# Layer 1's quantization without its clips, and layer 3's conditional product in fp32 with two batches in the array's halves

## The diff under test

In layer 1 the four clips go: of the weights (two operations), of the first product's activations (one of three passes), and of the hidden blocks (one of the passes of each of 64 blocks); what waited for a clip now waits for the operation before it. In layer 3 the second conditional product reads plain fp32: each batch has its own matmul of 64 weight columns and 256 data columns, and the two batches of a pair write the two halves of the output's partitions in turn. The hidden block is written once by ScalarE, its high and low parts and VectorE's low parts of the own matrices are gone, and GpSimd copies the own matrices as fp32 into two sets of columns, one for even and one for odd pairs.

```diff
@@ layer 1: weights
-            act.wait_ge(sem.w1_clip, 1)
+            act.wait_ge(sem.win_m, 1)
             nc.scalar.activation(m.stq[:], m.st[:], ACT.Identity, bias=m.nmagic[:]).then_inc(sem.win_q, 1)
...
-            def clip(done, t):
-                dve.wait_ge(done, 1)
-                nc.vector.tensor_scalar(t[:], t[:], MAGIC + 127.0, MAGIC - 128.0, ALU.min, ALU.max).then_inc(sem.w1_clip, 1)
...
@@ layer 1: quantize
-                    dve.wait_ge(sem.q_dve, 4 * c + h + 1)
-                    nc.vector.tensor_scalar(t, t, MAGIC + 32767.0, MAGIC - 32768.0, ALU.min, ALU.max).then_inc(sem.q_dve, 1)
-                for h in range(KD):
-                    i = 2 * c + h
-                    t = m.qt[:, c % 2, h]
-                    dve.wait_ge(sem.q_dve, 4 * c + h + 3)
+                    dve.wait_ge(sem.q_dve, 2 * c + h + 1)
                     nc.vector.tensor_scalar(t, t, MAGIC, None, ALU.subtract).then_inc(sem.q_int, 1)
@@ layer 1: output stage, VectorE
-            def clip(c, k):
+            def scaled(c, k):
                 t = c * KF1 + k
                 if k % 2:
                     dve.wait_ge(sem.g_round_odd, c * (KF1 // 2) + k // 2 + 1)
                 else:
                     dve.wait_ge(sem.g_round, c * (KF1 // 2) + k // 2 + 1)
-                nc.vector.tensor_scalar(m.hid[:, t], m.hid[:, t], MAGIC + 32767.0, MAGIC - 32768.0, ALU.min, ALU.max)\
-                  .then_inc(sem.g_clip, 1)
+                nc.vector.tensor_scalar(m.hid[:, t], m.hid[:, t], MAGIC, s1[:, WOUT_A][:, k:k + 1], ALU.subtract, ALU.mult)\
+                  .then_inc(sem.g_scaled, 1)
...
-                    if rep < NC - 1 or k < KF1 - 1:
-                        clip(c + (k + 1) // KF1, (k + 1) % KF1)
-                    dve.wait_ge(sem.g_clip, t + 1)
-                    nc.vector.tensor_scalar(m.hid[:, t], m.hid[:, t], MAGIC, s1[:, WOUT_A][:, k:k + 1], ALU.subtract, ALU.mult)\
-                      .then_inc(sem.g_scaled, 1)
+                    scaled(c, k)
@@ layer 3: TensorE
-                pe.wait_ge(sem.we_low, c * BPC + 2 * q + 2)
+                pe.wait_ge(sem.we_placed, c * BPC + 2 * q + 2)
                 for k in range(KF1):
                     if q == 0:
-                        pe.wait_ge(sem.h3a_low, c * KF1 + k + 1)
-                    last = products(nc, ps_e[:, q % 2, 0:PAIRED], [h[:, k, ts(q, P)] for h in (m.h3aH, m.h3aL)],
-                                    [w[:, k, columns(q)] for w in w2], k == 0, k == KF1 - 1)
+                        pe.wait_ge(sem.h3a_act, c * KF1 + k + 1)
+                    for b in (2 * q, 2 * q + 1):
+                        last = nc.tensor.matmul(ps_e[ts(b % 2, SEQ), q % 2, 0:D], m.h3a[:, k, ts(b, SEQ)], w2[q % 2][:, k, columns(b)],
+                                                start=k == 0, stop=k == KF1 - 1)
                 last.then_inc(sem.e_mm, 1)
@@ layer 3: ScalarE
-                        nc.scalar.activation(m.h3aH[:, j], ps_h[:, j % 4], ACT.Gelu, bias=bias(m, "c3_b1", j))
-                        nc.scalar.activation(ps_h[:, j % 4], ps_h[:, j % 4], ACT.Gelu, bias=bias(m, "c3_b1", j))\
-                          .then_inc(sem.h3a_act, 1)
+                        nc.scalar.activation(m.h3a[:, j], ps_h[:, j % 4], ACT.Gelu, bias=bias(m, "c3_b1", j)).then_inc(sem.h3a_act, 1)
...
-                        nc.scalar.copy(m.ye[:, q % 2, 0:SHARED], ps_e[:, q % 2, common:common + SHARED])
-                        nc.scalar.copy(m.ye[0:SEQ, q % 2, SHARED:D], ps_e[0:SEQ, q % 2, own:own + PART])
-                        nc.scalar.copy(m.ye[SEQ:P, q % 2, SHARED:D], ps_e[SEQ:P, q % 2, own + PART:own + 2 * PART]).then_inc(sem.ye_act, 1)
+                        nc.scalar.copy(m.ye[0:SEQ, q % 2, 0:SHARED], ps_e[0:SEQ, q % 2, PART:D])
+                        nc.scalar.copy(m.ye[0:SEQ, q % 2, SHARED:D], ps_e[0:SEQ, q % 2, 0:PART])
+                        nc.scalar.copy(m.ye[SEQ:P, q % 2], ps_e[SEQ:P, q % 2, 0:D]).then_inc(sem.ye_act, 1)
@@ layer 3: VectorE (split_we and its calls go)
-                    for j in range(KF1):
-                        dve.wait_ge(sem.h3a_act, c * KF1 + j + 1)
-                        nc.vector.tensor_tensor(m.h3aL[:, j], ps_h[:, j % 4], m.h3aH[:, j].bitcast(F32), ALU.subtract)\
-                          .then_inc(sem.h3a_low, 1)
-                        if j < 2:
-                            split_we(c, rep, j)
@@ layer 3: GpSimd
-                pool.tensor_copy(m.w2H[:, :, part(b)], m.we[:, ds(e, 1)].rearrange("p e k o -> p (e k) o")).then_inc(sem.we_high, 1)
+                pool.tensor_copy(w2[b // 2 % 2][:, :, part(b)], m.we[:, ds(e, 1)].rearrange("p e k o -> p (e k) o")).then_inc(sem.we_placed, 1)
```

More of the change, by code:

```diff
@@ L744, in _ @@
             body(4, 4)
-            act.wait_ge(sem.w1_clip, 2)
+            act.wait_ge(sem.wout_m, 1)
             nc.scalar.activation(m.w_out[:], m.st2[:], ACT.Identity, bias=m.nmagic[:]).then_inc(sem.wout_q, 1)
@@ L797, in _ @@
             body(1, 1)
-            clip(sem.win_m, m.st)
             body(2, 2)
-            clip(sem.wout_m, m.st2)
             segments(dve, [3, NC], body)
@@ L1023, in _ @@
             odd(0, 1)
-            clip(0, 0)
             segments(dve, [0, 1, NC - 1, NC], body)
@@ L1308, in layer3_shared, with columns @@
     W = m.work
[L1310 to L1315, removed]
+    SHARED, PAIRED = D - PART, D + PART
+    COMMON = slice(PART, D)
+    def columns(b):
+        return slice(0, D) if b % 2 == 0 else slice(PART, PAIRED)
     def part(b):
[L1319 to L1322, removed]
+        return slice(0, PART) if b % 2 == 0 else slice(D, PAIRED)
+    for name, shape, at in (("x3H", [2, KD, CH], 112), ("x3L", [2, KD, CH], 120),
                             ("zH", [KD, CH], 132), ("zL", [KD, CH], 136), ("shH", [KS, CH], 140), ("shL", [KS, CH], 148)):
         place(nc, m, name, [P] + shape, F32R, W + at * KB)
+    for i in range(2):
+        place(nc, m, f"w2F{i}", [P, KF1, PAIRED], F32, W + 10 * i * KB)
+    place(nc, m, "h3a", [P, KF1, CH], F32, W + 80 * KB)
     place(nc, m, "we", [P, NE, KF1, PART], F32, W + 28 * KB)
@@ L1350, in layer3_shared @@
     expert_memory(nc, m)
-    w1, w2, sw1, sw2 = (m.c3w1H, m.c3w1L), (m.w2H, m.w2L), (m.sw1H, m.sw1L), (m.sw2H, m.sw2L)
+    w2 = (m.w2F0, m.w2F1)
+    w1, sw1, sw2 = (m.c3w1H, m.c3w1L), (m.sw1H, m.sw1L), (m.sw2H, m.sw2L)
     CUTS = [0, 1, 2, 3, NC - 1, NC, NC + 1]
@@ L1398, in body @@
                             if rep == 1:
-                                pe.wait_ge(sem.h3a_low, KF1)
+                                pe.wait_ge(sem.h3a_act, KF1)
                             elif rep >= 2 and j >= 2:
@@ L1406, in body @@
                         else:
-                            pe.wait_ge(sem.h3a_low, c * KF1 + j - 3)
+                            pe.wait_ge(sem.h3a_act, c * KF1 + j - 3)
                         for k in range(KD):
@@ L1452, in hidden @@
                     if main:
-                        pe.wait_ge(sem.h3a_low, c * KF1 + j + 5)
+                        pe.wait_ge(sem.h3a_act, c * KF1 + j + 5)
                     for k in range(KD):
@@ L1486, in batches @@
                 if rep == 0 and q < 2:
-                    pe.wait_ge(sem.raw_low, 1)
-                pe.wait_ge(sem.we_low, c * BPC + 2 * q + 2)
+                    pe.wait_ge((sem.raw_placed, sem.raw_odd)[q], 1)
+                pe.wait_ge(sem.we_placed, c * BPC + 2 * q + 2)
                 for k in range(KF1):
                     if q == 0:
-                        pe.wait_ge(sem.h3a_low, c * KF1 + k + 1)
-                    last = products(nc, ps_e[:, q % 2, 0:PAIRED], [h[:, k, ts(q, P)] for h in (m.h3aH, m.h3aL)],
-                                    [w[:, k, columns(q)] for w in w2], k == 0, k == KF1 - 1)
+                        pe.wait_ge(sem.h3a_act, c * KF1 + k + 1)
+                    for b in (2 * q, 2 * q + 1):
+                        last = nc.tensor.matmul(ps_e[ts(b % 2, SEQ), q % 2, 0:D], m.h3a[:, k, ts(b, SEQ)], w2[q % 2][:, k, columns(b)],
+                                                start=k == 0, stop=k == KF1 - 1)
                 last.then_inc(sem.e_mm, 1)
@@ L1561, in body @@
                             act.wait_ge(sem.t3_mm, c * PAIRS + q - 1)
-                        common, own = ((2 * PART, 0), (0, SHARED))[q % 2]
-                        nc.scalar.copy(m.ye[:, q % 2, 0:SHARED], ps_e[:, q % 2, common:common + SHARED])
-                        nc.scalar.copy(m.ye[0:SEQ, q % 2, SHARED:D], ps_e[0:SEQ, q % 2, own:own + PART])
-                        nc.scalar.copy(m.ye[SEQ:P, q % 2, SHARED:D], ps_e[SEQ:P, q % 2, own + PART:own + 2 * PART]).then_inc(sem.ye_act, 1)
+                        nc.scalar.copy(m.ye[0:SEQ, q % 2, 0:SHARED], ps_e[0:SEQ, q % 2, PART:D])
+                        nc.scalar.copy(m.ye[0:SEQ, q % 2, SHARED:D], ps_e[0:SEQ, q % 2, 0:PART])
+                        nc.scalar.copy(m.ye[SEQ:P, q % 2], ps_e[SEQ:P, q % 2, 0:D]).then_inc(sem.ye_act, 1)
                         if rep >= 2 and q == 0:
```

(24 more changed lines are left out.)

## What the kernel has to compute

```python
# layer 1, feed-forward: fake quantization of weights (8 bit) and of activations (16 bit)
def quantize_w8_per(w, axis):
    amax = jnp.clip(jnp.max(jnp.abs(w), axis=axis, keepdims=True), 1e-08, None)
    scale = 127.0 / amax
    w_q = jnp.clip(jnp.round(w * scale), -128.0, 127.0) / scale
def quantize_a16(x):
    amax = jnp.clip(jnp.max(jnp.abs(x)), 1e-08, None)
    scale = 32767.0 / amax
    x_q = jnp.clip(jnp.round(x * scale), -32768.0, 32767.0) / scale
hidden = jax.nn.gelu(quantize_a16(x) @ W_in_sim + b_in, approximate=False)   # 256 -> 1024
out = quantize_a16(hidden) @ W_out_sim + b_out                               # 1024 -> 256

# layer 3, conditional part: HID 1024, shared output 192, own output of each batch's expert 64
h = jax.nn.gelu(jnp.einsum('bni,ih->bnh', x, W1) + b1, approximate=False)
shared_x = jnp.einsum('bnh,ho->bno', h, W2) + b2
expert_x = jnp.einsum('bnh,bhp->bnp', h, We[indices]) + be[indices][:, None, :]
return jnp.concatenate([shared_x, expert_x], axis=-1)
```

## Baseline

| what | value |
|---|---|
| median of 3 runs | 1450.44 us (1450.12 to 1452.72) |
| the profiled execution | 1444.53 us |
| span of its profile | 1442.8 us |
| TensorE matmul (PE) busy | 1199.1 us (83%) |
| TensorE weight load (PEld) busy | 911.5 us (63%) |
| VectorE (DVE) busy | 894.9 us (62%) |
| ScalarE (ACT) busy | 735.3 us (51%) |
| GpSimd (POOL) busy | 461.9 us (32%) |
| the core's granted TensorE clock, mean | 0.927 |

### One profiled run, no edit

The page is one execution under the profiler, slowest core; times in us unless marked ns, Lnnn a source line. Parts: engine busy times, 40 slices in busy tenths (PEclk is TensorE's granted clock), DMA queues, the critical chain, the costliest instruction groups (busy, mean ns, idle before and its releaser), DMA issues. The chain is left out here.

```text
span 1442.8 us, 22524 instructions
## 1 busy us (share of the span) xinstructions
PE 1199.1 (83%) x6327; PEld 911.5 (63%) x6328; DVE 894.9 (62%) x1695; ACT 735.3 (51%) x1448; POOL 461.9 (32%) x406
## 2 busy tenths in 40 slices
PE   3689997455967664899999699999999849999995
PEld 2543332122434442687888588888888748999995
DVE  2425447797989992544343565665665649777773
ACT  1324443564965451354353355444656249777773
POOL 2200000684336664300000213333223255555554
PEclk9999999686987876999999899999999969999998
DMA  5000000100001003313210400111003976555543
GB/s 197 1 0 1 0 1 1 58 0 0 0 16 43 0 0 111 123 59 90 85 58 0 81 1 30 45 45 44 32 11 103 233 275 153 89 88 83 87 72 40
DMA packets 79345, 85.06 MB, mean 59 GB/s; under 512 B 15404, under 2 KB 72228, under 8 KB 79140
## 3 DMA queue, kind: packets, MB, share of 16 engines
q1 hardware_dynamic: 56610, 52.08, 12.7%
q0 software_dynamic: 16608, 27.08, 9.4%
q10 hardware_dynamic: 6050, 4.99, 1.1%
HBM read 52.79 MB, written 31.33 MB: 58 GB/s over the span
## 5 line engine op out<-in xcount | busy, mean ns | idle before, releaser
L1914 POOL DMA_INDIRECT out<-eo,zw x78 | 134.0, 1718 | 116.1 <-DMA out<-eo,zw 96.3
L74 PE MATMUL ex_h<-zxH,w1c 128*128 128x256 f32 x624 | 123.7, 291 | 4.3 <-DVE w1c L2031 2.8
L74 PE MATMUL ex_o<-ewHL,exH 128*128 x624 | 114.0, 283 | 0.0
L74 PEld LDWEIGHTS ex_h<-zxH,w1c 128*128 128x128 f32 x624 | 101.4, 194 | 6.1 <-DVE w1c L2031 4.2
L1040 PE MATMUL l_o<-gH,w_out 128*128 128x512 f32 x128 | 68.4, 534 | 42.5 <-POOL gL L976 26.5
L1151 ACT ACTIVATE h2H__5181<-l_h,biases 128x512 fp32r<-128x512 f32 x64 | 44.1, 689 | 111.1 <-PE l_h L74 106.7
L1828 POOL CAST w2H<-we 128x512 fp32r x64 | 40.9, 660 | 181.3 <-PE l_e L74 174.7
L74 PEld LDWEIGHTS ex_o<-ewHL,exH 128*128 128x128 f32 x624 | 97.3, 192 | 0.0
L416 PE MATMUL l_h<-Y,cnw 128*128 128x512 f32 x192 | 89.4, 609 | 4.1 <-PEq L303 4.1
L74 PE MATMUL ex_h<-zxL,w1c 128*128 128x256 f32 x312 | 89.1, 286 | 0.0
L74 PE MATMUL ex_o<-ewHL,exL 128*128 x312 | 88.4, 283 | 0.0
(11 more groups left out here) (327 smaller groups left out, 3518.7 us busy)
## 6 DMA issues: line engine op xcount, KB each, us to landing
cw<-in_c_w SPq DMA_DIRECT2D x64, 256.0 KB, 3.0
zr<-z_rows SPq DMA_DIRECT2D x78, 129.0 KB, 2.1
z_rows<-pad SPq DMA_DIRECT2D x32, 258.0 KB, 5.6
ew<-in_ew POOLq DMA_DIRECT2D x12, 512.0 KB, 9.3
X<-in_xT SPq DMA_DIRECT2D x8, 512.0 KB, 11.3
out<-xt ACTq DMA_DIRECT2D x8, 512.0 KB, 3.3
cw<-in_c_wT SPq DMA_DIRECT2D x8, 256.0 KB, 7.2
raw_w<-in_f_w SPq DMA_DIRECT2D x2, 1024.0 KB, 6.3
```

What stands on the lines that cost most here:

```text
L74: last = nc.tensor.matmul(out, weights[a], data[b], start=start and n == 0, stop=stop and n == len(PARTS) - 1)
L1914: pool.indirect_dma_start(out, bass.IndirectOffsetOnAxis(ap=m.zw[:, t // 2 % KEPT, t % 2, 1:2].bitcast(I32), axis=0), m.eo[:, t % RING], N ...
```

## Expected

VectorE was taken to bound layer 1's output stage and TensorE layer 3's shared phase. Layer 3's 57 plus 8 less about 15 us gave 50, layer 1's 28 plus 5 made 83 us: 1367 us, 8 times in 10 between 1342 and 1392.

## On the chip

The kernel now needs 2.7% less time.

| kernel | median, us | runs | ratio to before (95% interval) |
|---|---|---|---|
| before | 1450.28 (1449.84 to 1452.72) | 4 | 1 |
| the change | 1411.21 (1409.84 to 1414.47) | 4 | 0.9731 (0.9710 to 0.9751) |

The change is 39.1 us faster. 83 us were forecast, and the range of 1342 to 1392 us does not hold the time.

What follows compares the result with a forecast made beforehand.

Steps and rivals of the forecast that it cites:

- 16 matmuls of 0.108 us for a pair, so 1.8 us less a pair and 57 us in all: Layer 3's shared phase: a pair's 16 fp32 matmuls take 1.7 us against 3.5 us; 57 us less over 32 pairs.
- The deduction of 15 us in layer 3: Layer 3: about 15 us taken off for the routing's chain, GpSimd's scatter and the last scatter's padding DMA, then later than TensorE.
- The 8 us for TensorE's waits in layer 3: Layer 3: some 8 us gained as TensorE's waits on VectorE's low parts end.
- Layer 1 at 28 us for the output stage and 5 us ahead of it: Layer 1: two thirds of the hidden blocks' clip time gained, 28 us, plus 5 us for clips of weights and first activations.
- the limiting engine: Layer 1's output stage: VectorE, busy all 36 of 36 us, is the limit; TensorE at clock 0.82 is not.
- 42 us were forecast: Layer 1's output stage: 64 clips of hidden blocks, 663 ns each on the mean, take 42 us on VectorE.
- as the prediction had named it: Layer 1's output stage: VectorE's low parts will wait for ScalarE, which the clip used to fill; no separate size given.
- The way to the other side, that the halves share no time and a pair takes 6.1 us,: Layer 3: fp32 matmuls cost 0.38 us each, layer 3 loses 83 us, end near 1500 us; chance of slower 0.04.

## Review

### Why the prediction was wrong

**The main cause of the measured outcome.** The kernel got 39 us faster because VectorE lost work, and not because TensorE did. With layer 1's part alone the kernel took 1428.2 us against 1447.1 us: the clips are worth 19 us by these medians and 22 us by the ratio of all runs. With layer 3's part alone it took 1436.1 us, 11 us less by the medians and 15 us by the ratio. In layer 3's shared phase TensorE has the same 315 us of work before and after. Of its idle time there 13.5 us went, and 12.2 us of the idle time before were waits for the low parts that VectorE made. A kernel that kept the old three products and made no low parts took 1429.8 us, 17 us less by the medians, which shows that the new form of the product adds nothing to the gain.

**The step that failed: 16 matmuls of 0.108 us for a pair, so 1.8 us less a pair and 57 us in all.** The pace was right, the count was not. The pace was read off layer 2's records in the trace, and the count off the program. An fp32 matmul leaves two records in the trace, so a pair has 32, and 32 times 0.113 us are 3.6 us, beside the 3.5 us of the 24 fp32r matmuls before. TensorE's work in the phase was 314.9 us before and 314.7 us after, so of the 57 us nothing came. The trace before had it: 256 records of layer 2's product for the program's 128 matmuls. With half of the product left out, so that a pair has the 16 records that were counted, the kernel took 1374.9 us.

The Trainium skill states in "FP8 and Floating Point Precision", section TensorE Precision Notes, that true fp32 takes four passes through the array. An estimate from that page, at one column a cycle, is four times 256 columns at 2.4 GHz, 427 ns a matmul, and 213 ns if two run side by side. The trace agrees: at a granted clock of 1.00 the 16 matmuls of a pair took 3.60 us, 225 ns each, and with one batch's matmuls in a row two records of 0.216 us make 432 ns.

**The deduction of 15 us in layer 3** for what would hold the phase back once TensorE had less to do was of the right kind. It was only not reached, since TensorE had no less to do. In the kernel with half the product TensorE's work in the phase fell by about 54 us and the time by 36 us, so 17 to 18 us were held back. Of these, 10.7 us are more idle time of TensorE in the phase. The rest, 6 to 7 us, lies outside the phase, and no run shows that it is due to the routing: the stretch behind it varies by several us between traces.

**The 8 us for TensorE's waits in layer 3** were too few: 13.5 us of idle time went in the phase.

**Layer 1 at 28 us for the output stage and 5 us ahead of it.** Measured are 19.0 and 5.1 us. The direction and the limiting engine were right, the share was too high. The 64 clips of the hidden blocks took 40.5 us (42 us were forecast, from the mean of 48 of them), and VectorE's busy time in the stage fell by 33.8 us (129.1 to 95.4). But its idle time grew by 14.8 us (6.9 to 21.7), 13.7 of it for ScalarE's high parts, as the prediction had named it, though it gave it too little room. Moving the scaling one block ahead removed 10.2 us of that wait and brought no time, 1413.8 us: VectorE's operations then took 10.1 us more. In the kernel before, a scaling on VectorE takes 0.47 us alone and 1.5 us when it starts while an operation of GpSimd runs. That this is what holds the stage now is read from the traces; no run took GpSimd's operations away. The Trainium skill, "GPSIMD Engine Reference", section Key points, says that GpSimd shares its SBUF interfaces (those of the on-chip buffer) with VectorE and contends with VectorE's instructions in a 2-port mode or with two SBUF inputs. The two durations agree with a contention; in which mode the scaling ran, no run here shows.

**The way to the other side, that the halves share no time and a pair takes 6.1 us,** did not come true, but it was a real danger. With all of one batch's matmuls in a row a pair took 6.25 us and the kernel 1487.7 us, slower than before. The change avoids it by the order of its loops. The Trainium skill, "TensorEngine Tiling (Array Packing)", section Key Properties, says that different tiles can run matmuls in parallel. The traces agree for batches that alternate, where two records start 0.007 us apart; in a row a record starts only every 0.216 us.

### What to carry to other kernels

Before a pace from a trace is multiplied by a count from a program, count the records of the same form and divide them by the matmuls that the program issues: fp32 has two records here. Where an engine looks full, ask also what its idle rest waits for; in layer 3 the whole gain lay in 15.6 us of idle time of an engine that was busy for 95% of the phase. And when fp32 matmuls with 64 weight columns are put into the halves of the array, let the halves alternate after one or two matmuls; eight in a row cost 76 us here.

### What was not expected of the hardware

Three fp32r matmuls of 320 columns for a pair of batches (3.5 us for 24) and plain fp32 with two batches in the halves (3.6 us for 32 records) cost TensorE the same within about 0.1 us. Exchanging two loops of the latter costs 76 us of the kernel's time. And in layer 1's output stage VectorE's waiting and the time of its operations changed places one for one, 10.2 us less of the one and 10.1 us more of the other.
